# Attention and feed-forward layers in one kernel: context laid out by channels, shifted tokens scaled by ScalarE, gate product ahead of the group scale

**Profile.** The page is one execution under the profiler, slowest core; times in us unless marked ns, Lnnn a source line. Parts: engine busy times, 40 slices in busy tenths (PEclk is TensorE's granted clock), DMA queues, the critical chain, the costliest instruction groups (busy, mean ns, idle before and its releaser), DMA issues.

```text
span 1584.9 us, 51563 instructions
## 1 busy us (share of the span) xinstructions
PE 1515.3 (96%) x18178; PEld 1408.6 (89%) x18178; DVE 1289.4 (81%) x2745; ACT 946.1 (60%) x1811; POOL 951.9 (60%) x1642
## 2 busy tenths in 40 slices
PE   5689999999999999999999999999999999999986
PEld 4579999999999999999999999999999999999976
DVE  6668888888888888888888888888888888888852
ACT  4356665666656566666566665656666656666542
POOL 3545666666566666566666656666656666765642
PEclk8789999999999999999999999999999999999988
DMA  6000000000000000000000000000000000000000
GB/s 217 1 15 22 13 20 20 20 7 20 20 13 20 20 7 20 20 13 20 20 20 7 20 20 13 20 20 9 18 20 13 20 20 20 7 20 20 2 8 14
DMA packets 29500, 33.20 MB, mean 21 GB/s; under 512 B 2272, under 2 KB 27168, under 8 KB 29344
## 3 DMA queue, kind: packets, MB, share of 16 engines
q1 hardware_dynamic: 29472, 32.81, 6.3%
HBM read 24.42 MB, written 8.39 MB: 21 GB/s over the span
## 4 chain that ended last, share of the span: by engine, by line
PE 76%; POOL 9%; DVE 6%; ACT 4%; issue 3%; DMA 1%; POOLq 1%; SPq 1%; DVEq 0%; ACTq 0%
PE bank L428 18%; PE bank L412 13%; PE bank L435 9%; PE bank L445 8%; PE bank L419 5%; PE bank L791 4%; PE bank L590 4%; PE bank L855 3%; PE bank L459 3%; DVE ab_t L1425 2%; POOL gn_sq L1762 2%; PE bank L863 2%; PE bank L480 2%; POOL gn_var L1760 2%; POOL gn_rstd L1764 2%
## 5 line engine op out<-in xcount | busy, mean ns | idle before, releaser
L1771 POOL TENSOR_TENSOR h_lo<-cd_t,h_hi 128x256 fp32r<-128x256 f32 x192 | 152.9, 805 | 216.9 <-ACT h_hi L1162 216.9
L1147 ACT ACTIVATE cd_p<-bank,kcols 128x512 f32<-128x512 f32 x256 | 188.9, 779 | 19.7 <-PE bank L773 19.7
L1404 DVE TENSOR_TENSOR ab_p<-bank,decay 128x512 f32<-128x512 f32 x256 | 158.6, 681 | 20.7 <-PE bank L590 20.3
L1475 DVE TENSOR_REDUCE mx<-bank 128x4 f32<-128x512 f32 x256 | 158.9, 683 | 15.1 <-PE bank L731 12.2
L412 PE MATMUL bank<-cd_x_hi,d_gate_hi 128*128 128x256 f32 x384 | 112.6, 315 | 3.1 <-ACT cd_x_hi L1022 1.6
L1507 DVE SCALAR_TENSOR_TENSOR cd_t<-cd_t,bank 128x256 f32<-128x256 f32 x192 | 79.8, 416 | 39.8 <-ACT cd_t L1155 36.5
L1155 ACT ACTIVATE cd_t<-bank 128x256 f32<-128x256 f32 x192 | 72.9, 380 | 62.1 <-PE bank L419 62.0
L855 PE MATMUL bank<-d_down_hi,h_hi 128*128 128x256 f32 x384 | 108.2, 304 | 0.5 <-ACT h_hi L1162 0.5
L412 PE MATMUL bank<-cd_x_hi,d_up_lo 128*128 128x256 f32 x384 | 101.3, 285 | 0.0
L412 PE MATMUL bank<-cd_x_hi,d_up_hi 128*128 128x256 f32 x384 | 101.1, 283 | 0.0
L412 PE MATMUL bank<-cd_x_hi,d_gate_lo 128*128 128x256 f32 x384 | 100.8, 284 | 0.0
(11 more groups left out here) (273 smaller groups left out, 5609.6 us busy)
## 6 DMA issues: line engine op xcount, KB each, us to landing
xin<-in_x SPq DMA_DIRECT2D x32, 256.0 KB, 2.7
cin<-in_ctx SPq DMA_DIRECT2D x32, 256.0 KB, 2.9
out_x<-cd_xb SPq DMA_DIRECT2D x32, 256.0 KB, 2.2
decay<-in_decay SPq DMA_DIRECT2D x1, 1024.0 KB, 7.9
d_gate_landed<-in_d_gate SPq DMA_DIRECT2D x1, 768.0 KB, 6.9
d_up_landed<-in_d_up SPq DMA_DIRECT2D x1, 768.0 KB, 8.3
d_down_landed<-in_d_down SPq DMA_DIRECT2D x1, 768.0 KB, 9.7
bias<-in_bias SPq DMA_DIRECT2D x1, 512.0 KB, 8.9
```

What stands on the lines that cost most here:

```text
L1147: act.activation(flat(CD.p[:, g]), bank[:], ACT.Exp, bias=kcols[:, s, 1:2], scale=kcols[:, s, 0:1]).then_inc(r.drained(f"c_score{4 * s + g ...
L1404: dve.tensor_tensor(AB.p[:, g].rearrange("k c a q -> k c (a q)"), bank[:].rearrange("k (c n) -> k c n", c=NC), decay[:].rearrange("k (c h) ...
L1475: dve.tensor_reduce(mx[:].rearrange("q (c g) s a -> q g s c a", g=4)[:, g, s], bank[:].rearrange("q (c a k) -> q c a k", c=NC, a=2), AX_X, ...
L1771: pool.tensor_tensor(h_lo[:, i % 2, :], CD.t1[:, half_], raw(h_hi[:, i % 2, :]), ALU.subtract).then_inc(S["d_h_lo"].sem, 1)
```

**Old kernel.**

| | before |
|---|---|
| time, median of 3 runs | 1583.71 us (1583.4 to 1585.71) |
| profiled execution, own time / span | 1586.83 us / 1584.9 us |
| TensorE matmul (PE) busy | 1515.3 us, 96% |
| TensorE weight load (PEld) busy | 1408.6 us, 89% |
| VectorE (DVE) busy | 1289.4 us, 81% |
| ScalarE (ACT) busy | 946.1 us, 60% |
| GpSimd (POOL) busy | 951.9 us, 60% |
| mean granted TensorE clock | 0.978 |
| chain that ended last, TensorE's share | 76% |

**Task.**

```python
def A(query, key, value):              # query = layernorm(x), key = value = ctx
    q, k, v = per_head(query, W_Q), per_head(key, W_K), per_head(value, W_V)   # 16 heads of 16
    sim = einsum('bhnd,bhsd->bhns', xpos(q), xpos(k)) * decay
    ret = einsum('bhns,bhsd->bhnd', sim, v)
    ret = (ret - ret.mean(-1)) / sqrt(ret.var(-1) + GN_EPS)    # the group's scale, by head
    return (ret * silu(query @ g_w.T + g_b)) @ out_w.T + out_b
def B(x):                              # x = layernorm(x)
    x_prev = concatenate([zeros, x[:, :-1]], axis=1)
    xr = mu_r * x + (1 - mu_r) * x_prev
    xk = mu_k * x + (1 - mu_k) * x_prev
    return sigmoid(xr @ W_r.T) * (square(relu(xk @ W_k.T)) @ W_v.T)
def C(query, key, value):              # query = layernorm(x), key = value = ctx
    return softmax(heads(Q) @ heads(K).T / 4, masked) @ heads(V) @ Wo.T + bo
def D(x):                              # x = layernorm(x)
    return (silu(x @ wg.T) * (x @ wu.T)) @ wd.T
```

**Patch.** The context is laid out by channels on the host, so the kernel loads it as it needs it: `ctx_T` and its PSUM item are gone, ScalarE takes the high part from the loaded tile, and GpSimd, not VectorE, the low part. For the shifted tokens, ScalarE reads the transposed bank and writes the tokens before, scaled by 1 - mu, once for mu_k and once for mu_r (four activations in place of one copy); VectorE adds mu times the bank to it, and the subtraction that it made first is gone. The product of o and silu(gate) is made ahead (`a_og`), and the group's scale is multiplied in after it (`a_yg`). The low part of C's keys (`k_low`) goes from GpSimd to VectorE. `BANK_ITEMS` and the order of every engine's `body` are new; the projections q, k and v of the next group and the tail of B and C are now issued at the end of an iteration instead of at the start of the next.

```diff
@@ layout, tiles
-        cin = sb("cin", [P, GS, D])
+        cin = sb("cin", [P, GS, NC, P])
-        xs = sb("xs", [P, NC, GS, P + 1])
+        before = [sb(f"before{m}", [P, NC, GS, P]) for m in range(2)]
+        rest = sb("rest", [P, 2 * NC])
@@ SyncE
             def load_ctx(u):
                 if later(u):
-                    sp.wait_ge(*r.full(u - 1, "ctx_T"))
-                sp.dma_start(cin[:], io["ctx"][seqs(u)].rearrange("s p c -> p s c"))
+                    sp.wait_ge(*S["a_c_hi"].after(u - 1))
+                    sp.wait_ge(*S["a_c_lo"].after(u - 1))
+                sp.dma_start(cin[:], io["ctx"][seqs(u)].rearrange("s p c t -> p s c t"))
@@ TensorE
-            def ctx_T(u):
-                bank = r.bank("ctx_T")
...
-                transposes(bank, cin[:].rearrange("p s c -> p (s c)")).then_inc(r.filled("ctx_T"), 1)
@@ TensorE, end of body(k), the order before
-                if j is not None:
-                    c_attend(j, 0)
-                    c_scores(j, 1)
-                    c_less_max(j, 1)
-                    d_down(i, 3); d_down_lo(i, 3)
-                    x_T(n)
-                    d_down(i, 4)
-                    c_o_T(j, 0)
-                    d_down_lo(i, 4)
-                    ctx_T(n)
-                    d_down(i, 5)
-                    x1_T(u)
-                    d_down_lo(i, 5)
-                    c_v(u); c_v_lo(u)
-                    c_attend(j, 1)
@@ the same, the order after
+                    c_attend(j, 0)
+                    c_scores(j, 1)
+                    c_less_max(j, 1)
+                    x_T(n)
+                    d_down_lo(i, 3); d_down(i, 4); d_down_lo(i, 4)
+                    c_v(u); c_v_lo(u)
+                    x1_T(u)
+                    a_q(n); d_down(i, 5); a_q_lo(n); d_down_lo(i, 5)
+                    c_attend(j, 1)
+                    c_o_T(j, 0); a_k(n); c_o_T(j, 1); a_k_lo(n)
+                    b_key(u); b_key_lo(u)
+                    c_y_T(j); a_q_T(n)
+                    b_recept(u); c_out(j); c_out_lo(j); b_recept_lo(u)
+                    a_k_T(n)
+                    b_mix(u); b_mix_lo(u)
+                    a_v(n)
@@ ScalarE
             def ctx_hi(u):
-                act.wait_ge(*r.full(u, "ctx_T"))
-                act.activation(flat(c_hi), bank[:], ACT.Copy)
+                act.wait_ge(*S["ctx_in"].after(u))
+                act.activation(c_hi[:].rearrange("p c (s t) -> p c s t", s=GS), cin[:].rearrange("p s c t -> p c s t"), ACT.Copy)
-            def b_xs(u):
...
-                act.activation(xs[:, :, :, 1:P + 1].rearrange("p c s t -> p (c s) t"),
-                                          bank[:].rearrange("p (a t) -> p a t", t=P), ACT.Copy)
+            def b_before(u):
...
+                for m in range(2):
+                    for c in range(NC):
+                        ins = act.activation(before[m][:, c, :, 1:P], bank[:, c * 256:(c + 1) * 256].rearrange("p (s t) -> p s t", s=GS)[:, :, 0:P - 1],
+                                             ACT.Copy, scale=rest[:, NC * m + c:NC * m + c + 1])
+                ins.then_inc(S["b_before"].sem, 1)
@@ VectorE
+            def k_low(ch, k, it, n):
+                dve.wait_ge(*S[n + "_k_hi"].after(it))
+                dve.tensor_tensor(flat(ch.k_lo), k, raw(flat(ch.k_hi)), ALU.subtract)
-            def a_y(u):
-                dve.wait_ge(*r.read(u, "a_o_T"))
-                dve.wait_ge(*S["a_grstd"].after(u))
-                dve.tensor_tensor(by_head(flat(AB.p[:, 0])), by_head(AB.t1[:]), gn_rstd..., ALU.mult)
-            def a_yg(u):
-                dve.wait_ge(*S["a_y"].after(u))
-                dve.wait_ge(*S["a_sg"].after(u))
-                dve.tensor_tensor(AB.t2[:], flat(AB.p[:, 0]), flat(AB.p[:, 1]), ALU.mult)
+            def a_og(u):
+                dve.wait_ge(*r.read(u, "a_o_T"))
+                dve.wait_ge(*S["a_sg"].after(u))
+                dve.tensor_tensor(flat(AB.p[:, 0]), AB.t1[:], flat(AB.p[:, 1]), ALU.mult)
+            def a_yg(u):
+                dve.wait_ge(*S["a_og"].after(u))
+                dve.wait_ge(*S["a_grstd"].after(u))
+                dve.tensor_tensor(by_head(AB.t2[:]), by_head(flat(AB.p[:, 0])), gn_rstd..., ALU.mult)
             def b_shift(u):
-                dve.tensor_tensor(rows(AB.t1[:]), now, before, ALU.subtract)
...
-                        dve.scalar_tensor_tensor(rows(dst)[...], rows(AB.t1[:])[...], cols[...], xs[:, c, :, 0:P], ALU.mult, ALU.add)
+                for m, (dst, mu) in enumerate(((AB.qk[:, 0, :], "mu_k"), (AB.t2[:], "mu_r"))):
+                    for c in range(NC):
+                        ins = dve.scalar_tensor_tensor(dst[:, c * 256:(c + 1) * 256], bank[:, c * 256:(c + 1) * 256],
+                                                       cols[:, COL[mu] + c:COL[mu] + c + 1], flat(before[m][:, c]), ALU.mult, ALU.add)
@@ VectorE, body(k) after: first_stats(n) now stands behind the decays of A
+                    k_low(CD, CD.qk[:, 1, :], j, "c")
+                    first_stats(n)
+                    d_h(i, 0)
+                    c_max(j, 0, 0)
@@ GpSimd
+            def ctx_lo(u):
+                pool.wait_ge(*S["ctx_in"].after(u))
+                pool.wait_ge(*S["a_c_hi"].after(u))
+                pool.tensor_tensor(c_lo[...], cin[...], raw(c_hi[...]), ALU.subtract)
-            def k_low(ch, k, it, n):
-                pool.wait_ge(*S[n + "_k_hi"].after(it))
-                pool.tensor_tensor(flat(ch.k_lo), k, raw(flat(ch.k_hi)), ALU.subtract)
@@ host
-        "ctx": i["ctx_1024"],
+        "ctx": np.ascontiguousarray(np.transpose(i["ctx_1024"].reshape(SEQ, P, NC, P), (0, 3, 2, 1))),
```

More of the change, by code:

```diff
@@ L54 @@
 BANK_ITEMS = {
[5 rows of a table removed]
[L60 to L65, removed]
[3 rows of a table added]
+        ["recept", 0]],
+    "bank3": [["a_score7", 0], ["rough1", 1], ["rough7", 1], ["max_T", 1], ["a_y_T", 0], ["c_o0", 1], ["c_v", 0],
+        ["q_T", -1]],
+    "bank4": [["gate", 0], ["c_x_T", 1], ["rough3", 1], ["hidden5", 2], ["q", -1]],
+    "bank5": [["a_score3", 0], ["a_score4", 0], ["rough2", 1], ["rough5", 1], ["c_score2", 1], ["x_T", -1], ["k", -1],
+        ["c_out", 1]],
+    "bank6": [["a_score6", 0], ["rough0", 1], ["rough6", 1], ["hidden4", 2], ["a_out", 0], ["c_score6", 1], ["c_o1", 1],
+        ["key", 0], ["v", -1]],
+    "bank7": [["a_score0", 0], ["a_o", 0], ["a_o_T", 0], ["hidden3", 2], ["c_score1", 1], ["c_score7", 1], ["c_o_T0", 1],
+        ["mix", 0]],
 }
@@ L342, in body @@
                 n = group(k + 1)
+                j = group(k - 1)
                 i = group(k - 2)
+                if j is not None:
+                    mask(j)
                 if n is not None:
+                    load_ctx(n)
                     load_x(n)
-                    load_ctx(n)
-                    mask(n)
                 if i is not None:
@@ L384, in _ @@
             weight("d_down")
-            mask(1)
             for k in range(1, LOOP):
@@ L506, in a_v_lo @@
             def a_v_lo(u):
-                pe.wait_ge(*r.read(u, "ctx_T"))
+                pe.wait_ge(*S["a_c_lo"].after(u))
                 token_major_lo(r.bank("v"), "a_v", c_lo).then_inc(r.filled("v"), 1)
@@ L577, in a_attend @@
             def a_attend(u, s):
+                if s == 0:
+                    if r.reused(u, "a_o"):
+                        pe.wait_ge(*r.free(u, "a_o"))
                 for g in range(4):
@@ L779, in c_attend @@
             def c_attend(j, s):
+                if r.reused(j, f"c_o{s}"):
+                    pe.wait_ge(*r.free(j, f"c_o{s}"))
                 for g in range(4):
@@ L906, in body @@
                     a_gate_lo(u)
-                    a_scores(u, 0)
+                    a_scores(u, 1)
+                    a_attend(u, 0)
+                if j is not None:
+                    c_x_T(j)
                 if i is not None:
@@ L928, in body @@
                     c_rough(j, 0)
+                if i is not None:
+                    d_hidden_lo(i, 1)
                 if u is not None:
-                    c_k(u)
                     a_o_T(u)
                 if i is not None:
-                    d_hidden(i, 3)
-                if u is not None:
-                    c_k_lo(u)
+                    d_hidden(i, 2)
+                    d_hidden_lo(i, 2)
                 if j is not None:
@@ L938, in body @@
                 if i is not None:
-                    d_hidden(i, 2)
-                    d_hidden_lo(i, 2)
+                    d_hidden(i, 3)
+                    d_hidden_lo(i, 3)
+                if u is not None:
+                    c_k(u)
+                if i is not None:
                     d_down(i, 0)
@@ L943, in body @@
                     d_down(i, 1)
-                    d_hidden_lo(i, 3)
+                if u is not None:
+                    c_k_lo(u)
+                if i is not None:
                     d_hidden(i, 4)
+                    d_down_lo(i, 1)
+                    d_hidden_lo(i, 4)
                 if j is not None:
```

(220 more changed lines are left out.)

212 lines of the change are left out of this document (39 added, 173 removed), and 8 rows, old and new, of the table BANK_ITEMS.

**Outcome.** Run time went up by 1.2%.

| | before | after |
|---|---|---|
| time, median | 1583.56 us (1582.71 to 1585.71) | 1602.81 us (1601.79 to 1605.28) |
| ratio, 95% interval | | 1.0122 (1.0104 to 1.0139), slower |
| span of the profiled execution | 1584.9 us | 1600.1 us |
| TensorE busy | 1515.3 us, 96% | 1503.9 us, 94% |
| VectorE busy | 1289.4 us, 81% | 1273.4 us, 80% |

The last line is worked out from the starts of the input's transposes in the two traces, as a mean of 20 groups. 32 groups of 0.756 us more make 24 us; the two ends of the run give some 5 us back.

A forecast was written before the change was run, and what follows sets the result against it. TensorE was taken to bound the kernel: 1583.7 us less 14 us for the context transposes and 9 us for the wait gives 1561 us. With small new waits, the likeliest time was 1565 us, range 1550 to 1585 us.

The forecast's parts named there:

- TensorE sets the pace: 400 to 1400 us: TensorE busy 993.89 of 1000 us, so only its work or work leading to its wait counts.
- its transposes of the context: TensorE, each group: removing the four context transposes frees 0.44 us, 14 us over 32 groups.
- The wait ahead of a_y_T: TensorE waits 0.3 us per group for VectorE's a_yg; multiplying the gate in earlier saves 0.29 us, 9 us in all.
- some small waits should open: All engines: new orders open small waits in place of the closed one, moving the likeliest time from 1561 to 1565 us.
- The strongest way to the other side: VectorE late, input statistics ahead of row maxima; TensorE waits 1.3 us per group, about 1600 us; slower had chance 0.13.
- VectorE loses work: VectorE, off the path: loses the context's low part (681 ns) and a similar-sized shift subtraction, takes one subtraction from GpSimd.

**Why the prediction was wrong.**

It forecast 1565 us (1550 to 1585), faster; the kernel took 1602.81 us, 1.22% slower than before.

The main cause: in the new orders the chain from the transposes of x1 over ScalarE's copies and VectorE's row of work to layer A's first scores takes longer than what TensorE has to do in the same stretch, so TensorE waits 1.0 us in every group. From the transposes of x1 to the first scores TensorE had 17.1 us to do before (from 992.90 to 1009.97 us) and has 15.0 us after (from 1003.07 to 1018.03 us, 0.4 us of small waits among them): A's gate, the transposes of D's input and C's values now stand outside of this stretch, and less came in. The chain beside it takes 16.0 us: 2.85 us until VectorE starts the shift, 11.9 us of its row up to b_mixed (the product that empties the bank of mix, layer B's last matmul, which A's scores fill next), 0.7 us for b_mixed and 0.5 us until the scores start. 16.0 less 15.0 is the 1.0 us that TensorE loses there. In the kernel before, the same chain ended 2.9 us ahead of the scores (start us, duration us; the transposes of x1 and the scores on TensorE, the shift and b_mixed on VectorE):

```profile
992.90 0.60 PE L445 MATMUL bank<-ident,ab_t 128*128 128x128 f32 x4
1009.97 0.51 PE L459 MATMUL bank<-ab_qv_hi,ab_k_hi 32*128 32x256 f32 x8
```

```profile
994.39 0.68 DVE L1438 TENSOR_TENSOR ab_t<-xs 128x512 f32<-128x512 f32 x1
1006.42 0.69 DVE L1458 SCALAR_TENSOR_TENSOR ab_p<-ab_t,bank 128x512 f32<-128x512 f32 x1 [0.23 <-PE bank L435]
```

Against those 2.9 us stand 2.1 us that TensorE has less to do in the stretch, 1.25 us by which b_mixed ends later after x1's transposes (15.46 us for 14.21), and the 0.5 us between b_mixed and the scores: 1.0 us is missing. The 1.25 us lie in the start of the shift, which now waits for four scaled copies behind the context's high part. That VectorE's row sets the time was shown by making it lighter: with the mean and variance ahead of layers C and D taken over 32 of the 256 channels, 0.5 us a group less ahead of b_mixed and 0.9 us less ahead of the decays that follow it, and nothing else touched, the kernel took 1581.87 us, 21 us less. With the old shift of tokens put back, b_mixed came 0.56 us later, and a group took 0.56 us more.

Point by point:

- TensorE sets the pace, so its transposes of the context are worth their 0.44 us, 14 us in all. Right in kind, too large: with this part alone, in the old orders, the kernel took 1576.82 us, 0.58% less than before, and a group 0.26 us less. A wait of 0.2 us opened ahead of A's attend.
- The wait ahead of a_y_T closes and gives 0.29 us a group, 9 us. It closed, and gave 0.17 us a group: with the gate's product added the kernel took 1571.84 us. (The product left behind the scale takes 1.2 us and not the 0.69 of the sum, which still closes the wait.) The two together are worth 0.43 us a group where 0.73 was forecast.
- "The order of every engine is new, and some small waits should open": this is the step that failed. It was priced at 4 us, for small waits. The kernel with both parts in the old orders and the kernel after are 31 us apart (1571.84 and 1602.81 us), and in the stretch from 400 to 1400 us TensorE is idle 25 us after, where it was idle 6 us before and 6.5 us with both parts in the old orders. The old orders left 2.9 us between the end of b_mixed and A's scores; the new ones spent more than that. The new order could be read for most of it: the gate, its low part and x3_T moved from ahead of the scores to behind them, 2.0 us of TensorE's work.
- The strongest way to the other side, VectorE late and TensorE waiting 1.3 us in each group for about 1600 us, named the right engine and the right time, but the wrong place: the row maxima are not waited for, A's scores are. That its time came out is in part luck, as it set 1.3 us of waits against gains of 0.73 us that measured 0.43. Slower was given a chance of 0.13.
- VectorE loses work, so it is off the path. It did lose work, 850 to 827 us of 1000, and went onto the path, as it stood idle for 3.59 us in one piece and then had the whole row to do without a break.

What was ruled out: the bank that mix shares with A's first scores. With mix and recept exchanged the wait moved to the second scores and the kernel took 1603.04 us. Putting the old shift back in place of the four scaled copies: it took 1619.22 us, because VectorE's subtraction then ran into GpSimd's low part of the context and took 1.47 us for 0.68; what the copies would cost without that collision was not measured. Starting the row 0.5 us sooner, by putting the scaled copies ahead of the context's high part on ScalarE, gave 7 us (1595.70 us) and not the 16 expected, because the row itself became 0.22 us longer, about half of it where it takes in ScalarE's copies of q.

What stays open: how much of the 31 us goes to the order of TensorE alone, to those of VectorE and ScalarE, and to the other moved operations; these were not run apart. In the trace the low part of C's keys, which VectorE took over, has no share in the 1.0 us wait: VectorE takes it at 980.51 us, and stands idle for 3.59 us just ahead of the row.

**What to carry to other kernels.**

When a change comes with a new order of work, price the order by itself: between two points that meet, such as a transpose and the matmul that needs what follows from it, add up the limiting engine's own work and the chain beside it, and forecast the difference in every round. A mean busy share of 83% does not tell that an engine keeps up; look for a long idle time followed by a long row without any. And when exchanging a buffer makes a wait move to the next buffer, the buffer was not the cause.

**What the runs showed of the hardware.**

VectorE's operations with both inputs in SBUF waited for GpSimd here. The subtraction of the shift took 681 ns before and 1466 ns where GpSimd's low part of the context ran beside it; the product with the group scale took 692 ns before and 1201 ns after, where GpSimd takes a low part of D's hidden channels at the same time. The Trainium skill, page "SBUF — State Buffer", section "Who interferes with whom", says that such an instruction contends with a GpSimd instruction that reads SBUF, and that the one that came second is blocked and not slowed. The traces agree: the 1.47 us subtraction ended 0.55 us after the GpSimd operation did, which is nearly its own 0.68 us.

A late wait that stood first among six was followed by the time of the other five. In the chain of work of the kernel after, between the end of b_mixed and the scores:

```profile
1017.85 0.69 DVE ab_p L1463
1018.53 0.52 issue
1019.05 0.51 PE bank L462 x8
```

In the trace TensorE's queue goes through five further waits after the release (at 1018.56, 1018.66, 1018.75, 1018.85 and 1018.94 us), some 95 ns apart, all of them on things long done: half of the 1.02 us. With the lighter row the same five stood in the way from 1007.14 us on, and TensorE lost 0.5 us although b_mixed ended as it came free. In the kernel before, the queue went through its waits for these scores between 1008.43 and 1008.77 us, while earlier matmuls were still running, and the scores followed those without a wait. Putting the late wait last was not tried.
